# GPS layer on one Trainium2 core: the slot table's lane comparisons go from VectorE to GpSimd

## The chip, the cores and the metric

The kernel runs on 1 core of one Trainium2 chip. The metric is the device time of one execution in microseconds (us), and the median over runs is compared. The profile of one execution gives the times of instructions. The engines are called as the profile calls them: PE is TensorE (PEld its weight loads), DVE is VectorE, ACT is ScalarE, POOL is GpSimd, SP is SyncE; ACTq, POOLq and the like are an engine's sequencer or its DMA queue.

## The reference

One layer of a graph network with a mixture of experts, all in float32:

```python
xn = _layernorm(x)                                  # x: 6250 tokens x 256 channels
x = x + _L0_gnn_ref(xn, edge_index, edge_attr, ...)  # 106250 edges: relu(x[src] + edge_attr), summed by dst, MLP, norms
      + _L0_mix_ref(xn[None], ...)[0]                # linear attention
x = x + _L0_ffn_ref(_layernorm(x)[None], router_w, w1, w2, w3)[0]

# _L0_ffn_ref: 8 experts, each token goes to its best 2
logits = flat @ router_w.T
topk_probs, topk_idx = top_k(softmax(logits), 2)
gates = topk_probs / (sum(topk_probs) + 1e-9)
out = sum over the two experts e of gates[e] * w2[e] @ (silu(w1[e] @ t) * (w3[e] @ t))
```

The change touches only how the pairs (token, expert) are sorted into places for the experts.

## The kernel before, in words

The program is a row of stages, each a block at whose end all engines meet: layernorm, edges and attention, stray edges, the node MLP, the residual with the second layernorm and the router's logits, the dispatch (`dispatch_stage`, L1498), and the experts (`expert_stage`, L1701, twice: for the 53 tiles that are usual and for 3 that are seldom reached).

The dispatch gives each of the 12500 pairs a row ("slot") in a list that is ordered by expert and padded to tiles of 256 rows. It must end with two tables in SBUF, `row_of_slot` and `output_row_of_slot` (128 lanes x 114 columns; slot number = column * 128 + lane), from which the experts' gathers and scatter-adds on GpSimd read their row numbers. Its parts, by engine:

- SP loads all experts' weights (8 DMAs of 2176 KB, L1531) and waits for them.
- GpSimd makes small constants (L1536 to L1545, among them `iota_lanes`, the numbers 0 to 127 in each partition), and is then done with the stage.
- VectorE does the top two of eight, the counts and the prefix sums, and gets `row_of_pair`. From it come the pair's lane (low 7 bits, L1670) and column (the rest, L1671), as float tables of 125 partitions x 100 pairs.
- ACT issues one DMA that writes four words to each token's row (`row_extras`, L1555), and waits for its end.
- Then the slot table: the inverse of the list pair -> slot is made with matmuls. For each of the 100 pair columns one matmul multiplies a one-hot of the lane (125 x 128, `LANE`, in the trace `slot_lane_select`) with a one-hot of the column that holds the token's number (125 x 114, `COL`, in the trace `slot_column_token`), and all 100 add up in one PSUM bank (`INV`). The work goes in 20 groups of 5 pair columns, with two buffers for each operand. In each group VectorE does five `tensor_scalar` for `COL` (L1678) and one `tensor_tensor` of 640 columns for all five of `LANE` (L1679); PE waits for that and does five matmuls (L1569); from the third group on VectorE first waits until PE has read the buffer two groups back.
- Behind the groups VectorE makes `tile_expert` (L1682 to L1690), waits for the last matmul, and turns the bank into the two tables (L1692 to L1698).

Everything in a block is written out by hand, engine by engine: the order on an engine is that of the code, and semaphores are the only tie between engines. The experts' block begins for GpSimd with two memsets (L1765) and the first gathers of token rows (L1771).

Of the kernel before, what the change touches and what calls it, by code (L numbers as in the profile page):

```python
# [9 lines left out]
ALU = mybir.AluOpType  # L10
# [8 lines left out]
TR = 125  # L19
# [29 lines left out]
SLOTS = (FT + 1) * TT // 128  # L49
# [1434 lines left out]
def moe_stage(k, st):  # L1484
    W = k.sb("expert_weights", [128, NX, 2, WL], F16, st)
    te = k.sb("tile_expert", [1, FT + 1], I32, st)
    tef = k.sb("tile_expert_rows", [128, FT + 1], F32, st)
    used = k.sb("tiles_used", [1, 1], I32, st)
    k.row_of = k.sb("row_of_slot", [128, SLOTS], I32, st)
    k.sum_of = k.sb("output_row_of_slot", [128, SLOTS], I32, st)  # L1490
    with ExitStack() as low:
        dispatch_stage(k, low, W, te, tef, used)
    for lo, hi in ((0, USUAL), (USUAL, FT)):
        with ExitStack() as low:
            expert_stage(k, low, W, te, tef, used, lo, hi)


def dispatch_stage(k, st, W, te, tef, used):  # L1498
# [3 lines left out]
    nc, sb, sem, A = k.nc, k.sb, k.sem, k.A  # L1502
    two = range(2)
    GP = 5
    NG = NT * 2 // GP
    LANE = [sb(f"slot_lane_select{h}", [TR, GP, 128], F32, st) for h in two]
    COL = [sb(f"slot_column_token{h}", [TR, GP, SLOTS], F32, st) for h in two]
# [8 lines left out]
    pos, extra, ids = T("row_of_pair", [TR, NT, 2], I32), T("row_extras", [TR, NT, 4]), T("token_ids", [TR, NT], I32)  # L1516
    posf, posc, idf = T("row_of_pair_f", [TR, NT, 2]), T("column_of_pair", [TR, NT, 2], I32), T("token_ids_f", [TR, NT])
    lane, column = T("lane_of_pair_f", [TR, NT * 2]), T("column_of_pair_f", [TR, NT * 2])
    iol, spare = T("iota_lanes", [128, 128]), T("spare_rows", [128, SLOTS // 2, 2])
# [1 line left out]
    w_in = sem("expert_weights_in")  # L1521
    ready, shifted, exped, ranks, extra_done, extra_out = (sem(n) for n in (
        "route_consts", "logits_shifted", "exp_done", "ranks_full", "extras_done", "extras_out"))
    select_done, select_used = sem("slot_select_done"), sem("slot_select_used")
    INV = k.psum[0][:, 0:SLOTS]

    with nc.Block() as block:
        @block.sync
        def _(sp):
            for e in range(NX):  # L1530
                sp.dma_start(W[:, e, :, :], k.w_d[:, e, :, :]).then_inc(w_in, 16)  # L1531
            sp.wait_ge(w_in, 16 * NX)

        @block.gpsimd
        def _(pool):
            pool.memset(tri[:, :], 1.0)  # L1536
            pool.iota(back[:, :], [[-1, NX]], base=NX, channel_multiplier=0, allow_small_or_imprecise_dtypes=True).then_inc(ready, 1)
            pool.iota(iof[:, :], [[1, FT + 1]], base=0, channel_multiplier=0, allow_small_or_imprecise_dtypes=True).then_inc(ready, 1)
            pool.iota(ids[:, :], [[TR, NT]], base=0, channel_multiplier=1).then_inc(ready, 1)
            pool.iota(idf[:, :], [[TR, NT]], base=1, channel_multiplier=1, allow_small_or_imprecise_dtypes=True).then_inc(ready, 1)  # L1540
            pool.iota(iol[:, :], [[1, 128]], base=0, channel_multiplier=0, allow_small_or_imprecise_dtypes=True).then_inc(ready, 1)
            pool.iota(spare[:, :, :], [[0, SLOTS // 2], [128, 2]], base=N + 1, channel_multiplier=1,
                      allow_small_or_imprecise_dtypes=True).then_inc(ready, 1)
            pool.drain()
            pool.affine_select(out=tri[:, :], in_=tri[:, :], compare_op=ALU.is_gt, fill=0.0, base=0,  # L1545
                               pattern=[[1, TR]], channel_multiplier=-1).then_inc(ready, 1)

        @block.scalar
        def _(act):
# [8 lines left out]
        @block.tensor  # L1558
        def _(pe):
            pe.wait_ge(ready, 7)  # L1560
            pe.wait_ge(ranks, 1)
            flat = oh[:, :, :].rearrange("p t e -> p (t e)")
            pe.matmul(k.psum[6][0:TR, 0:NT * NX], tri[:, :], flat, start=True, stop=True)
            pe.matmul(k.psum[7][:, 0:NT * NX], k.ones[0:TR, :], flat, start=True, stop=True).then_inc(ranks, 1)

            for n in range(NG):
                pe.wait_ge(select_done, n + 1)
                for j in range(GP):
                    last = pe.matmul(INV, LANE[n % 2][:, j, :], COL[n % 2][:, j, :], start=n == 0 and j == 0, stop=n == NG - 1 and j == GP - 1)  # L1569
                last.then_inc(select_used, 1)  # L1570

        @block.vector
        def _(dve):
            tt, ts, red, drain = dve.tensor_tensor, dve.tensor_scalar, dve.tensor_reduce, dve.drain
# [68 lines left out]
            step, c = 1, 0  # L1643
            while step < NX:
# [4 lines left out]
                step, c = step * 2, 1 - c  # L1649
# [17 lines left out]
            ts(posc[:, :, :], pos[:, :, :], 7, None, ALU.arith_shift_right)  # L1667
            ts(pos[:, :, :], pos[:, :, :], 127, None, ALU.bitwise_and)
            drain()
            dve.tensor_copy(lane[:, :], pos[:, :, :].rearrange("p t i -> p (t i)"))  # L1670
            dve.tensor_copy(column[:, :], posc[:, :, :].rearrange("p t i -> p (t i)"))  # L1671
            drain()
            for n in range(NG):
                if n >= 2:
                    dve.wait_ge(select_used, n - 1)
                for j in range(GP):
                    c = n * GP + j
                    ts(COL[n % 2][:, j, :], iol[0:TR, 0:SLOTS], column[:, c:c + 1], idf[:, c // 2:c // 2 + 1], ALU.is_equal, ALU.mult)  # L1678
                tt(LANE[n % 2][:, :, :], iol[0:TR, :].unsqueeze(1).to_broadcast([TR, GP, 128]),  # L1679
                   lane[:, n * GP:(n + 1) * GP].unsqueeze(2).to_broadcast([TR, GP, 128]), ALU.is_equal).then_inc(select_done, 1)  # L1680

            tt(iot[:, :, :], iof[:, :].unsqueeze(2).to_broadcast([128, FT + 1, NX]),  # L1682
               ends[:, :].unsqueeze(1).to_broadcast([128, FT + 1, NX]), ALU.is_ge)
# [303 lines left out]
```

## Time and profile before

| | us |
|---|---|
| median of 3 runs | 2378.95 (2378.45 to 2395.01) |
| the profiled execution's own time | 2384.3 |
| its span (first to last instruction) | 2382.5 |
| busy in the span: PE / DVE / ACT / POOL | 1759.3 / 1178.9 / 801.6 / 1176.3 |

The profiled execution took 2384.3 us, of which the span is 2382.5; the 1.8 us around it are the launch. It is 5.35 us above the median of the runs. No engine is busy all the time: stages with different limits follow one another, so a row of the whole span says little on a change in one stage, and the rows of the stretch itself are read.

### The profile page before, as it was taken

What the parts mean: (1) busy time and instruction counts of PE and PEld (TensorE: products, weight loads), DVE (VectorE), ACT (ScalarE), POOL (GpSimd) and SP (SyncE); (2) the same over time, 40 slices, a digit from 0 to 9 for tenths busy, and PEclk for the clock granted to TensorE, in tenths of its full rate; (3) what the DMA queues carried; (4) which work ended last, traced back from release to release, by engine and by line L of the source; (5) the groups of instructions that cost most, each with busy time, mean ns of one, the idle gap of its engine ahead of it and who ended that gap; (6) DMA issues with size and microseconds to landing.
All of it is one profiled execution on the core that took longest, in us unless ns stands there. A gap on an engine that the chain in (4) does not pass through costs nothing. (4 is left out here: it accounts for less than half of the span.)

```text
span 2382.5 us, 33089 instructions
## 1 busy us (share of the span) xinstructions
PE 1759.3 (74%) x9918; PEld 1363.5 (57%) x9919; DVE 1178.9 (49%) x2737; ACT 801.6 (34%) x1613; POOL 1176.3 (49%) x1117
## 2 busy tenths in 40 slices
PE   3355666565555777567857898968479999999996
PEld 3333445443334444334534587858368888888885
DVE  7343445443444353344435556667944444444442
ACT  4222223221221232222322345844034444444442
POOL 1666666766667566666666400013024444444443
PEclk8677777776777788778878999976789999999998
DMA  7555556555555565555656445657812223222232
GB/s 241 180 166 169 187 184 203 190 183 165 184 178 168 164 220 177 174 186 194 198 176 209 159 156 188 215 164 219 298 32 44 45 46 48 47 44 44 44 46 34
DMA packets 141640, 355.83 MB, mean 149 GB/s; under 512 B 33066, under 2 KB 79305, under 8 KB 127227
## 3 DMA queue, kind: packets, MB, share of 16 engines
q0 software_dynamic: 66240, 156.59, 25.5%
q1 hardware_dynamic: 69068, 198.31, 23.5%
q10 hardware_dynamic: 6255, 0.10, 0.3%
q8 instruction: 24, 0.39, 0.1%
q14 instruction: 53, 0.43, 0.1%
HBM read 297.23 MB, written 57.68 MB: 149 GB/s over the span
## 5 line engine op out<-in xcount | busy, mean ns | idle before, releaser
L206 POOL DMA_INDIRECT gathered<-xn_rows,src_table x832 | 847.3, 1018 | 440.0 <-issue 245.7
L840 PE MATMUL bank<-edge_attr,dst_select 128*128 128x256 f32 x1664 | 469.3, 426 | 215.6 <-issue 173.2
L840 PEld LDWEIGHTS bank<-edge_attr,dst_select 128*128 128x128 f32 x1664 | 343.8, 212 | 323.4 <-issue 237.2
L1820 PE MATMUL bank<-rowsT_parts,expert_weights 128*128 128x256 f16 x3498 | 401.9, 274 | 9.8 <-issue 6.1
L1820 PEld LDWEIGHTS bank<-rowsT_parts,expert_weights 128*128 x3498 | 340.4, 98 | 57.8 <-issue 17.5
L1781 POOL DMA_INDIRECT out<-expert_out,output_row_of_slot x106 | 179.7, 1695 | 294.7 <-ACTq L1879 272.6
L655 DVE TENSOR_TENSOR edge_attr<-gathered,edge_attr 128x512 f32<-128x512 f32 x416 | 262.1, 690 | 57.0 <-DMA gathered<-xn_rows,src_table 49.3
L755 ACT ACTIVATE edge_attr<-edge_attr 128x2048 f32<-128x2048 f32 x104 | 198.7, 1910 | 219.5 <-DVE edge_attr L655 118.3
L1926 DVE SCALAR_TENSOR_TENSOR gated<-bank,silu 128x512 f32<-128x512 f32 x212 | 118.4, 558 | 181.2 <-ACT silu L1865 170.3
L1833 PE MATMUL bank<-expert_weights,gated_parts 128*128 x1802 | 205.5, 273 | 0.6 <-DVE gated_parts L1934 0.6
L1833 PEld LDWEIGHTS bank<-expert_weights,gated_parts 128*128 128x128 f16 x1802 | 176.2, 98 | 21.4 <-issue 1.1
L1934 DVE TENSOR_TENSOR gated_parts<-gated,gated_parts 128x512 f16<-128x512 f32 x212 | 120.0, 566 | 122.6 <-ACT gated_parts L1869 121.9
L675 DVE TENSOR_TENSOR key<-bank,b_k_rows 128x256 f32<-128x256 f32 (+1 forms) x49 | 20.5, 419 | 308.5 <-remote 268.6
L1865 ACT ACTIVATE silu<-bank 128x512 f32<-128x512 f32 x212 | 102.6, 484 | 187.3 <-PE bank L1820 178.0
L1869 ACT ACTIVATE gated_parts<-gated 128x512 f16<-128x512 f32 x212 | 110.7, 522 | 147.0 <-DVE gated L1926 145.4
L898 PE MATMUL bank<-kv_out_weights,key_fourth 128*128 128x256 f32 (+1 forms) x196 | 67.2, 476 | 122.3 <-issue 68.1
L647 DVE TENSOR_TENSOR dst_select<-iota_window,dst_partition 128x1024 f32<-128x1024 f32 x104 | 128.0, 1230 | 51.6 <-PE bank L840 29.5
L792 ACT ACTIVATE key_fourth<-bank 128x256 f32<-128x256 f32 (+1 forms) x49 | 18.8, 383 | 385.4 <-remote 329.3
L729 DVE SCALAR_TENSOR_TENSOR key<-bank,query_scale,rows_in 128x256 f32<-128x256 f32 (+1 forms) x49 | 23.7, 483 | 233.7 <-remote 209.2
L1771 POOL DMA_INDIRECT rows<-token_rows,row_of_slot x108 | 108.1, 1001 | 49.4 <-issue 31.9
L762 ACT ACTIVATE key_squared<-key 128x256 f32<-128x256 f32 (+1 forms) x49 | 20.4, 416 | 314.0 <-DVE key L675 257.5
L898 PEld LDWEIGHTS bank<-kv_out_weights,key_fourth 128*128 128x128 f32 (+1 forms) x196 | 44.1, 236 | 138.8 <-issue 72.0
(276 smaller groups left out, 2204.5 us busy)
## 6 DMA issues: line engine op xcount, KB each, us to landing
edge_attr<-in_edge_attr SPq DMA_DIRECT2D x104, 1024.0 KB
raw_weights<-in_L_ffn_w SPq DMA_DIRECT2D x32, 544.0 KB, 4.7
expert_weight_parts<-weight_parts SPq DMA_DIRECT2D x32, 544.0 KB, 3.1
expert_weights<-expert_weight_parts SPq DMA_DIRECT2D x8, 2176.0 KB, 24.7
gathered<-xn_rows,src_table POOLq DMA_INDIRECT x832
rows_in<-xn_rows SPq DMA_DIRECT2D x48, 128.0 KB
rows_in<-in_x SPq DMA_DIRECT2D x48, 128.0 KB
residual_rows<-key SPq DMA_DIRECT2D x48, 128.0 KB
```

Of the source, the lines that this page charges most:

```text
L206: pool.indirect_dma_start(out=rows[:, e, :], out_offset=None, in_=k.xn_d[:, :], in_offset=bass.IndirectOffsetOnAxis(ap=k.src[:, b, e:e + 1 ...
L647: dve.tensor_tensor(SEL[b % 3][:, :, :], k.iota[:, :].unsqueeze(1).to_broadcast([128, EK, WIN]), k.dstp[:, b, :].unsqueeze(2).to_broadcast ...
L655: last = dve.tensor_tensor(ea[:, e:e + ADDED, :], ga[:, e:e + ADDED, :], ea[:, e:e + ADDED, :], ALU.add)
L755: act.activation(EA[b % 3][:, :, :], EA[b % 3][:, :, :], ACT.Relu).then_inc(relu_done, 1)
L840: last = pe.matmul(WINP[j % 2][:, 0:C], SEL[j % 3][:, e, :], EA[j % 3][:, e, :], start=e == 0, stop=e == EK - 1)
L898: last = pe.matmul(TP[h][0:v, 0:C], Q2T[h][:, c, 0:v], KW[:, c, :], start=c == 0, stop=c == CB - 1)
L1781: pool.indirect_dma_start(out=k.acc_d[:, :], out_offset=bass.IndirectOffsetOnAxis(ap=k.sum_of[:, at:at + 1], axis=0), in_=YS[i % 2][:, t, ...
L1820: last = pe.matmul(bank[:, jj * TT:(jj + 1) * TT], w(e, wp, at + b * step, 128), X16[h][:, xp, b, :], start=n == 0, stop=n == 3 * CB - 1)
L1833: last = pe.matmul(YP[h][:, t * C:(t + 1) * C], G16[h][:, gp, j * TT + t * 128:j * TT + (t + 1) * 128], w(e, wp, W2S + j * C, C), start=n ...
L1869: last = act.activation(G16[h][at, 0, s * 512 + cols.start:s * 512 + cols.stop], GF[r][at, cols], ACT.Copy)
L1926: last = dve.scalar_tensor_tensor(GF[r][at, cols], (H1 if tail else H3)[r][at, cols], SG / (SX * SW), SIL[r][at, cols], ALU.mult, ALU.mult)
L1934: last = dve.tensor_tensor(low, GF[r][at, cols], G16[h][at, 0, to], ALU.subtract)
```

## The change

The lane one-hots are now made by GpSimd, with five `tensor_scalar` of 128 columns a group (100 in all), each of which compares `iota_lanes` with one column of the lane numbers as a per-partition scalar. VectorE keeps the five `COL` operations of a group. One semaphore (`slot_select_done`) becomes two, one for each operand, and PE waits for both ahead of each group. GpSimd starts when the lane numbers are there (`lane_numbers_ready`), and both GpSimd and VectorE wait, from the third group on, until PE has read the buffers of two groups back.

```diff
-    select_done, select_used = sem("slot_select_done"), sem("slot_select_used")
+    column_done, lane_ready, lane_done, select_used = (sem(n) for n in (
+        "slot_column_done", "lane_numbers_ready", "slot_lane_done", "slot_select_used"))
...
             pool.affine_select(out=tri[:, :], in_=tri[:, :], compare_op=ALU.is_gt, fill=0.0, base=0,
                                pattern=[[1, TR]], channel_multiplier=-1).then_inc(ready, 1)
+            pool.wait_ge(lane_ready, 1)
+            for n in range(NG):
+                if n >= 2:
+                    pool.wait_ge(select_used, n - 1)
+                for j in range(GP):
+                    last = pool.tensor_scalar(LANE[n % 2][:, j, :], iol[0:TR, :], lane[:, n * GP + j:n * GP + j + 1], None, ALU.is_equal)
+                last.then_inc(lane_done, 1)
...
             for n in range(NG):
-                pe.wait_ge(select_done, n + 1)
+                pe.wait_ge(lane_done, n + 1)
+                pe.wait_ge(column_done, n + 1)
                 for j in range(GP):
                     last = pe.matmul(INV, LANE[n % 2][:, j, :], COL[n % 2][:, j, :], start=n == 0 and j == 0, stop=n == NG - 1 and j == GP - 1)
                 last.then_inc(select_used, 1)
...
-            dve.tensor_copy(lane[:, :], pos[:, :, :].rearrange("p t i -> p (t i)"))
+            dve.tensor_copy(lane[:, :], pos[:, :, :].rearrange("p t i -> p (t i)")).then_inc(lane_ready, 1)
...
                 for j in range(GP):
                     c = n * GP + j
-                    ts(COL[n % 2][:, j, :], iol[0:TR, 0:SLOTS], column[:, c:c + 1], idf[:, c // 2:c // 2 + 1], ALU.is_equal, ALU.mult)
-                tt(LANE[n % 2][:, :, :], iol[0:TR, :].unsqueeze(1).to_broadcast([TR, GP, 128]),
-                   lane[:, n * GP:(n + 1) * GP].unsqueeze(2).to_broadcast([TR, GP, 128]), ALU.is_equal).then_inc(select_done, 1)
+                    last = ts(COL[n % 2][:, j, :], iol[0:TR, 0:SLOTS], column[:, c:c + 1], idf[:, c // 2:c // 2 + 1], ALU.is_equal, ALU.mult)
+                last.then_inc(column_done, 1)
```

On VectorE, before, the two kinds of operation took turns from the lane and column numbers on (the pattern of the last two rows goes on to the twentieth group):

```order
L1670 CAST lane_of_pair_f<-row_of_pair 125x100
L1671 CAST column_of_pair_f<-column_of_pair 125x100
L1678 TENSOR_SCALAR slot_column_token<-iota_lanes,column_of_pair_f,token_ids_f 125x114 x5
L1679 TENSOR_TENSOR slot_lane_select<-iota_lanes,lane_of_pair_f 125x640
L1678 TENSOR_SCALAR slot_column_token<-iota_lanes,column_of_pair_f,token_ids_f 125x114 x5
L1679 TENSOR_TENSOR slot_lane_select<-iota_lanes,lane_of_pair_f 125x640
```

Now, at the same place on VectorE (line numbers are 8 to 9 higher in the changed kernel):

```order
L1679 CAST lane_of_pair_f<-row_of_pair 125x100
L1680 CAST column_of_pair_f<-column_of_pair 125x100
L1687 TENSOR_SCALAR slot_column_token<-iota_lanes,column_of_pair_f,token_ids_f 125x114 x100
L1690 TENSOR_TENSOR tile_past<-iota_tiles,expert_ends 128x456
L1693 TENSOR_REDUCE tile_expert_rows<-tile_past 128x57
```

The 100 column operations stand in one row, with nothing between them, and the 20 operations of 640 columns are gone from VectorE.

On GpSimd, before, the stage ended with the constants, and the next rows are those of the experts:

```order
L1541 IOTA iota_lanes 128x128
L1542 IOTA spare_rows 128x114
L1545 AFFINE_SELECT earlier_partition<-earlier_partition 125x125
L1527 UNCONDITIONAL_BRANCH
L1760 UNCONDITIONAL_BRANCH
L1765 MEMSET gated_parts_0 128x2x256 x2
```

Now, at the same place on GpSimd:

```order
L1542 IOTA iota_lanes 128x128
L1543 IOTA spare_rows 128x114
L1546 AFFINE_SELECT earlier_partition<-earlier_partition 125x125
L1553 TENSOR_SCALAR slot_lane_select<-iota_lanes,lane_of_pair_f 125x128 x100
L1528 UNCONDITIONAL_BRANCH
L1768 UNCONDITIONAL_BRANCH
```

The 100 lane comparisons have come in between the stage's constants and its end.

## Rows read from the trace of the kernel before

**Rows 1.** The chain that ended last, in order of time (start us, us, what): its beginning.

```profile
1737.44 0.99 POOL gated_parts L1765 x2
...
1746.28 5.24 PE bank L1820 x24
```

**Rows 2.** Waits in 1660 to 1745 us: who for whom, us in total, times, longest.

```profile
POOL gated_parts L1765 <- POOLq L1527: 68.9, 1, 68.9
...
PE bank L1569 <- DVE slot_lane_select L1679: 25.3, 18, 14.8
```

**Rows 3.** Groups by line and shape, 1693.5 to 1737.3 us: busy, mean ns | idle before.

```profile
L1569 PE MATMUL bank<-slot_column_token,slot_lane_select 125*128 125x114 f32 x200 | 29.2, 298 | 25.4 <-DVE slot_lane_select L1679 25.3
L1678 DVE TENSOR_SCALAR slot_column_token<-iota_lanes,column_of_pair_f,token_ids_f 125x114 f32<-125x114 f32 x100 | 26.7, 336 | 0.7 <-PE bank L1569 0.6
...
L1679 DVE TENSOR_TENSOR slot_lane_select<-iota_lanes,lane_of_pair_f 125x640 f32<-125x640 f32 x20 | 16.4, 820 | 0.0
```

**Rows 4.** Timeline: the table's first groups and one later group (start us, us, engine).

```profile
1693.30 0.21 DVE L1670 CAST lane_of_pair_f<-row_of_pair 125x100 f32<-125x100 int32 x1
...
1693.71 1.33 DVE L1678 TENSOR_SCALAR slot_column_token<-iota_lanes,column_of_pair_f,token_ids_f 125x114 f32<-125x114 f32 x5
...
1695.83 6.01 PE L1569 MATMUL bank<-slot_column_token,slot_lane_select 125*128 125x114 f32 x30 [14.82 <-DVE slot_lane_select L1679]
...
1701.63 0.82 DVE L1679 TENSOR_TENSOR slot_lane_select<-iota_lanes,lane_of_pair_f 125x640 f32<-125x640 f32 x1
1702.37 1.33 DVE L1678 TENSOR_SCALAR slot_column_token<-iota_lanes,column_of_pair_f,token_ids_f 125x114 f32<-125x114 f32 x5
...
1702.50 1.37 PE L1569 MATMUL bank<-slot_column_token,slot_lane_select 125*128 125x114 f32 x10 [0.66 <-DVE slot_lane_select L1679]
1703.61 0.82 DVE L1679 TENSOR_TENSOR slot_lane_select<-iota_lanes,lane_of_pair_f 125x640 f32<-125x640 f32 x1
```

**Rows 5.** Timeline: the end of the table and of the stage.

```profile
1733.33 0.82 DVE L1679 TENSOR_TENSOR slot_lane_select<-iota_lanes,lane_of_pair_f 125x640 f32<-125x640 f32 x1
1734.07 0.62 DVE L1682 TENSOR_TENSOR tile_past<-iota_tiles,expert_ends 128x456 f32<-128x456 f32 x1
...
1734.20 1.37 PE L1569 MATMUL bank<-slot_column_token,slot_lane_select 125*128 125x114 f32 x10 [0.61 <-DVE slot_lane_select L1679]
...
1735.90 0.25 DVE L1692 TENSOR_SCALAR token_of_slot<-bank 128x114 f32<-128x114 f32 x1
...
1737.44 0.99 POOL L1765 MEMSET gated_parts<- 128x512 f16 x2 [68.89 <-POOLq L1527]
```

**Rows 6.** GpSimd's groups by line and shape, whole span: busy, mean ns of one.

```profile
L1542 POOL IOTA spare_rows<- 128x114 f32 x1 | 0.8, 757 | 0.0
...
L1545 POOL TENSOR_SCALAR_AFFINE_SELECT earlier_partition<-earlier_partition 125x125 f32<-125x125 f32 x1 | 0.3, 297 | 0.2 <-issue 0.2
...
L1541 POOL IOTA iota_lanes<- 128x128 f32 x1 | 0.2, 235 | 0.0
```

**Rows 7.** VectorE's groups by line and shape, whole span: busy, mean ns of one.

```profile
L1480 DVE TENSOR_SCALAR tokens<-residual_in,ln_mv,ln_std 125x256 f32<-125x256 f32 x50 | 17.0, 408 | 1.3
...
L1914 DVE TENSOR_SCALAR gate_terms<-rows,tile_expert_rows 128x2 f32<-128x2 f32 x54 | 12.0, 222 | 0.0
...
L1913 DVE TENSOR_TENSOR gate_terms<-rows 128x2 f32<-128x2 f32 x54 | 8.1, 151 | 0.0
```

**Rows 8.** Stretches: us, busy PE, PEld, DVE, ACT, POOL, then PEclk, DMA share, GB/s.

```profile
1693.70:1700.00 6.30, 4.17 (x19) 4.17 (x20) 5.70 (x18) 0.00 (x0) 0.00 (x0) 0.50 1.01 430
1700.00:1730.00 30.00, 20.89 (x153) 18.03 (x151) 30.00 (x91) 0.00 (x0) 0.00 (x0) 1.00 0.57 140
1720.00:1722.00 2.00, 1.37 (x10) 1.19 (x10) 2.00 (x7) 0.00 (x0) 0.00 (x0) 1.00 0.59 7
1722.00:1724.00 2.00, 1.37 (x10) 1.19 (x10) 2.00 (x7) 0.00 (x0) 0.00 (x0) 1.00 0.30 3
1724.00:1726.00 2.00, 1.37 (x10) 1.19 (x10) 2.00 (x7) 0.00 (x0) 0.00 (x0) 1.00 0.01 4
```

## The prediction

> **What bounds the kernel now.** I read the chain that ended last first, and looked for the place where the change sits. The part of the chain that the trace gives begins with GpSimd's first work for the experts, two memsets at 1737.44 us, and runs from there over the experts' matmuls to the end [rows 1]. So whatever delays or advances that memset moves the whole rest of the program one for one. The list of waits says what the memset waited for: 68.9 us in one piece for the meeting of the engines at the end of the dispatch [rows 2]. GpSimd is idle through the slot table, and any work given to it there takes nothing from anybody's engine time.
>
> Who is late at that meeting? The timeline of the end shows it [rows 5]: the last lane operation begins at 1733.33 us, the last five matmuls run from 1734.20 to 1735.57, VectorE reads the bank at 1735.90, and the memset follows at 1737.44. The slot table is on the path. Within it the groups by line show VectorE with no idle time to speak of (0.7 us ahead of the column operations, 0.0 ahead of the lane operations), while PE sat idle 25.4 us, 25.3 of them for the lane operation [rows 3]. VectorE paces the table.
>
> The beat is read from the timeline: one lane operation begins at 1701.63, the next at 1703.61, a period of 1.98 us [rows 4]. Of it the five column operations take 1703.61 - 1702.37 = 1.24 us and the lane operation the other 0.74 (1702.37 - 1701.63). PE's share is 1.37 us a group at full clock. In the first 6.3 us the granted clock was 0.50, the lower level (1.2 GHz), and three groups took 6.01 us, 2.0 each [rows 4, 8]; behind that it was 1.00 [rows 8].
>
> The second thing that a block's end needs is the DMAs. Their share of the engines is 0.59 in 1720 to 1722 us, 0.30 in 1722 to 1724 and 0.01 behind that [rows 8]: the last transfer of the stage ends near 1724, some 12 us ahead of the table. That is the floor under any gain here. The last lane operation ended at 1733.33 + 0.82 = 1734.15, VectorE read the bank at 1735.90; if that were at 1724.2, 11.7 us would be saved, 0.5% of the time, and no more.
>
> **The change, part by part.** *Removed:* 20 lane operations on VectorE, 0.74 us of the beat each, 14.8 us in sum. VectorE is left with 1.24 us a group, less than PE's 1.37, so VectorE no longer sets the pace by its own work.
>
> *Added:* 100 lane comparisons on GpSimd, 5 a group. The trace has no such operation on GpSimd, so I bound it. The nearest row is the affine select of 125x125, which also reads float32 from SBUF, compares and writes it: 297 ns [rows 6]. The comparison has a lane number per partition to fetch besides. What that costs is seen only on VectorE: two operations on 128x2, one of them with a per-partition number, take 222 and 151 ns, so 71 ns [rows 7]. That makes 0.37 us. From below: a constant of 128x128 that reads nothing takes 235 ns [rows 6], 1.18 us a group, which is less than PE needs. From above: the slowest operation of such a size, the constant of 128x114 made in two levels, takes 757 ns [rows 6], 3.79 us a group. I take 0.37, since the affine select is the same kind of work on the same columns: 5 x 0.37 = 1.85 us a group.
>
> *Moved together:* GpSimd's comparisons now run beside VectorE's column operations. The trace has no stretch in which both work on SBUF data without a pause, so this cost is bounded too. At the lower end it is nothing. At the upper end the two take turns, and a group costs both: 1.85 + 1.24 = 3.09 us. In between lies what the column operations need the memory for. Two operations of the same form, 256 and 114 columns, take 408 and 336 ns [rows 3, 7], so 72 ns for 142 columns, 0.51 ns each; a column operation streams for 114 x 0.51 = 58 ns of the 248 (1.24 / 5) that it has in the beat, and is otherwise setting up. I take that middle: each comparison is held up by one such stream, 5 x 0.058 = 0.29 us a group. The new beat is 1.85 + 0.29 = 2.14 us, against 1.98.
>
> The Trainium skill has a rule on this (SBUF — State Buffer, section "Who interferes with whom"): a VectorE operation that streams one input through both of its ports, as `tensor_scalar` can, shares a pair of ports with GpSimd as a lock, and the second one is held until the first is done with its whole instruction. Rows 3 and 7 agree as far as they go: 0.51 ns a column is twice as fast as the lane operation with its two inputs, whose 640 columns took 820 ns. By the rule read strictly, a group costs 3.09 us; by the rows of one engine alone it costs 1.85. No row here shows both engines at once.
>
> *Waits.* PE waits for two semaphores in place of one; the second is there early, as VectorE's part is shorter, so it costs nothing. GpSimd's own wait from the third group on is for matmuls that ended long before: a comparison group ends, PE starts 0.05 us later (before: 1701.63 + 0.82 = 1702.45 to 1702.50 [rows 4]) and needs 1.37 us, and GpSimd is 2.14 us on with the next group by then. If that cover goes (a comparison under 0.3 us) PE sets the pace, and the gain is capped by the floor. Behind GpSimd's comparisons nothing is queued but the memsets of the next stage, which wait for the meeting anyway; no DMA is behind them. VectorE, far ahead, is held to two groups in front of PE, and does the tile table (from 1734.07 before [rows 5]) during the last groups, beside PE's last matmuls as now.
>
> *Sum.* The lane numbers are ready at 1693.30 + 0.21 = 1693.51 [rows 4]; GpSimd starts at about 1693.6. 20 x 2.14 = 42.8 us later, at 1736.4, the last group is ready; PE needs 0.05 + 1.37, and VectorE reads the bank near 1737.9, where it did so at 1735.90. The first three groups at the lower clock take PE 2.0 each and hide behind 2.14. So +2.0 us: 2384.3 + 2.0 = 2386.3 us for an execution like the profiled one, and 2378.95 + 2.0 = 2381.0 on the median, 0.1% slower, which no measurement would tell from nothing. (About 1%, 23.8 us, is what a measurement of this kernel can tell from no change.)
>
> **The rivals.** *PE paces (faster, little).* The comparisons take 0.25 us or less and the engines do not disturb each other. Then PE starts at 1693.6 + 1.18 + 0.05 = 1694.8, does three groups in 6.0 us and 17 in 17 x 1.37 = 23.3, ends at 1724.1, at the floor: -11.7 us, 2367 us. For it: the rows of constants at 235 ns [rows 6]. Against it: the affine select, which already needs 297 ns without a number to fetch.
>
> *The two engines take turns.* Beat 3.09 us, 20 x 3.09 = 61.8, last group at 1755.4, +21.0 us: 2400 us, 0.9% slower, just within the bound; from a comparison of 0.40 us on ((3.23 - 1.24) / 5, the bound's beat worked out below) it is over it. For it: the column operations stream two columns at a time, so they do use more of the memory's paths than one. Against it: they stream only 58 of their 248 ns. By the skill's rule above this is the case to be expected when either side holds the ports for its whole instruction.
>
> *A comparison is slow on GpSimd (slower).* At GpSimd's comparisons the price decides alone: at 757 ns a comparison the beat is 3.79 us, 20 x 3.79 = 75.8, the last group is ready at 1769.4, VectorE reads the bank 1.5 us later, +35.0 us: 2414 us. By the same sum the time changes by 20 x beat - 40.8 us, so it crosses +1% at a beat of (23.8 + 40.8) / 20 = 3.23 us: 0.65 us an operation, or 0.59 with the small disturbance. For it: the row of 757 ns, which shows that columns of the same count can cost three times as much there [rows 6]. Against it: that row is a two-level pattern, and the comparison walks 128 neighbours as the 235 and 297 ns rows do.
>
> *It does less than it says.* GpSimd's first operation of this kind could cost a start of its own, once; the trace's first affine select shows 0.2 us of idle time ahead of it [rows 6], so this is small against the rest.
>
> **How the numbers follow.** My forecast (beat 1.8 to 2.6 us, -5 to +11 us) gets 0.45; PE pacing 0.13; taking turns 0.20, of which a third is over the bound, as 0.40 us is close to 0.37; the slow comparison 0.22, of which 0.15 is beyond 1%. Faster by over 1% is shut out by the floor: 0.01 for what I can't see. Slower by over 1%: 0.07 + 0.15 = 0.22. Within 1%: 0.77. The range goes from the PE-paced end, 2367, to the upper bound of one comparison, 2414; the likeliest case's own range is 2374 to 2392.
>
> **What would show it.** In the profile of the changed kernel: GpSimd's comparisons at about 0.37 us and 100 of them in some 43 us; the beat of PE's groups at 2.14; PE's idle time charged to the lane operation, not the column one; VectorE idle for PE between its groups; the column operations somewhat longer than 336 ns or not. The memset at 1737.44 moves by as much as the time does. The forecast is wrong if the comparisons take over 0.6 us, if the column operations grow to several times their length, or if the last transfer of the stage, not the table, ends the block.

## The result, and the profile after

The changed kernel is slower by 0.8%: median 2404.17 us over 16 runs against 2384.21 us of the kernel before over 16 runs, ratio 1.0084 with a 95% interval of 1.0058 to 1.0111, which is 20 us. (The 2378.95 us of the prediction are the median of the first three of those runs of before.) So the change is slower, clear of the noise, while the interval reaches to both sides of the 1% that the chances were worked out for.

The chain that ended last begins again with GpSimd's memsets for the experts, as in [rows 1], now at 1765.71 us:

```profile
1765.71 0.99 POOL gated_parts L1773 x2
```

The list of waits in 1660 to 1775 us (who for whom, us in total, times, longest) answers [rows 2]:

```profile
DVE slot_column_token L1687 <- PE bank L1578: 25.1, 18, 2.5
...
PE bank L1578 <- POOL slot_lane_select L1553: 24.0, 20, 15.6
...
POOL gated_parts L1773 <- POOLq L1528: 4.4, 1, 4.4
```

PE waits for GpSimd in each of the 20 groups (before, for VectorE in 18), and VectorE waits for PE. GpSimd, idle for 68.9 us in one piece before, now waits 25.1 us for the lane numbers and 4.4 us at the end. The groups by line and shape in 1702.5 to 1770 us (busy, mean ns | idle before) answer [rows 3]:

```profile
L1553 POOL TENSOR_SCALAR slot_lane_select<-iota_lanes,lane_of_pair_f 125x128 f32<-125x128 f32 x100 | 58.5, 623 | 25.1 <-DVE lane_of_pair_f L1679 25.1
L1578 PE MATMUL bank<-slot_column_token,slot_lane_select 125*128 125x114 f32 x200 | 49.6, 435 | 24.0 <-POOL slot_lane_select L1553 24.0
...
L1687 DVE TENSOR_SCALAR slot_column_token<-iota_lanes,column_of_pair_f,token_ids_f 125x114 f32<-125x114 f32 x100 | 31.2, 387 | 25.2 <-PE bank L1578 25.1
```

The 100 comparisons keep GpSimd busy for 58.5 us without a gap: 0.585 us each, where the prediction had 0.37 and, with the disturbance, 0.43. (The mean of 623 ns is the length of one; their records overlap, so the pace is the busy time over the count.) The beat is in the timeline (start us, us, engine), which answers [rows 4]:

```profile
1702.50 0.21 DVE L1679 CAST lane_of_pair_f<-row_of_pair 125x100 f32<-125x100 int32 x1
...
1705.82 2.48 PE L1578 MATMUL bank<-slot_column_token,slot_lane_select 125*128 125x114 f32 x10 [15.61 <-POOL slot_lane_select L1553]
1708.34 1.57 DVE L1687 TENSOR_SCALAR slot_column_token<-iota_lanes,column_of_pair_f,token_ids_f 125x114 f32<-125x114 f32 x5 [2.49 <-PE bank L1578]
...
1708.72 2.48 PE L1578 MATMUL bank<-slot_column_token,slot_lane_select 125*128 125x114 f32 x10 [0.42 <-POOL slot_lane_select L1553]
...
1711.62 2.48 PE L1578 MATMUL bank<-slot_column_token,slot_lane_select 125*128 125x114 f32 x10 [0.42 <-POOL slot_lane_select L1553]
```

PE's groups follow each other at 2.90 us (1708.72 to 1711.62), five comparisons of 0.58, against 1.98 before. The end of the table, as in [rows 5], with one GpSimd comparison of the last group:

```profile
1759.08 1.07 POOL L1553 TENSOR_SCALAR slot_lane_select<-iota_lanes,lane_of_pair_f 125x128 f32<-125x128 f32 x1
1759.13 0.63 DVE L1690 TENSOR_TENSOR tile_past<-iota_tiles,expert_ends 128x456 f32<-128x456 f32 x1
...
1761.36 2.48 PE L1578 MATMUL bank<-slot_column_token,slot_lane_select 125*128 125x114 f32 x10 [0.86 <-POOL slot_lane_select L1553]
1763.88 0.28 DVE L1700 TENSOR_SCALAR token_of_slot<-bank 128x114 f32<-128x114 f32 x1 [2.71 <-PE bank L1578]
...
1765.71 0.99 POOL L1773 MEMSET gated_parts<- 128x512 f16 x2 [4.40 <-POOLq L1528]
```

The last group alone came later than the beat, 3.34 us behind the one before it (1758.02 to 1761.36): one of its comparisons lasted 1.07 us, beside VectorE's two-input operation for the tile table (1759.13).

The measure for everything below is the stretch from the lane numbers (the CAST row) to that memset: 1702.50 to 1765.71, 63.21 us; before, 1693.30 to 1737.44, 44.14. The 19.07 us between them, part by part: the table from its first to its last operand took 58.49 us (1702.82 to 1761.31, GpSimd's 100 in one row) against 40.44 (1693.71 to 1734.15), +18.05; from the last operand to the reading of the bank 2.57 us (1761.31 to 1763.88) against 1.75 (1734.15 to 1735.90), +0.82; the start -0.09; from the reading to the memset 1.83 against 1.54, +0.29. The spans of the two profiled executions differ by 27.1 us, but 9.2 of these lie ahead of the lane numbers (1702.50 against 1693.30), where the kernels do the same work, and behind the memset the changed one is 1.2 us shorter. The stretch, not the span, shows what the change did, and its 19.1 us agree with the 20 of the medians.

### The profile page after: what moved, and what is told of

Read it like the earlier page. It is cut to its first block and busy times, and to the rows that moved or that the text cites. A ratio compares the mean times of both kernels' runs of the same rounds, so it can differ in the third digit from the quotient of the medians.

```text
span 2409.6 us, 33189 instructions
## 1 busy us (share of the span) xinstructions
PE 1772.7 (74%) x9918; PEld 1375.8 (57%) x9919; DVE 1170.9 (49%) x2717; ACT 800.5 (33%) x1613; POOL 1239.2 (51%) x1217
## 5 line engine op out<-in xcount | busy, mean ns | idle before, releaser
L840 PE MATMUL bank<-edge_attr,dst_select 128*128 128x256 f32 x1664 | 455.1, 418 | 188.6 <-issue 163.1
L840 PEld LDWEIGHTS bank<-edge_attr,dst_select 128*128 128x128 f32 x1664 | 336.0, 208 | 294.0 <-issue 219.3
L854 PE MATMUL bank<-row_scaled,key_squared 128*128 128x257 f32 (+1 forms) x196 | 63.6, 453 | 88.9 <-issue 46.3
```

The lines of the kernel that those rows point to most:

```text
L840: last = pe.matmul(WINP[j % 2][:, 0:C], SEL[j % 3][:, e, :], EA[j % 3][:, e, :], start=e == 0, stop=e == EK - 1)
```

## The experiments

The question was why a comparison takes 0.585 us. Theory A: it is slow on GpSimd by itself. Theory B: it is the 0.37 us of the prediction, and VectorE's column operations hold it up.

**A price list.** The kernel before, with blocks of bare operations ahead of the dispatch (ten of each on GpSimd alone, then both engines at once):

```diff
+    with nc.Block() as block:
+        @block.gpsimd
+        def _(pool):
+            for i, (h, j) in enumerate(places):
+                pool.tensor_scalar(LANE[h][:, j, :], IOL, ONE(i), None, ALU.is_equal)
+            pool.drain()
...
+    with nc.Block() as block:
+        @block.gpsimd
+        def _(pool):
+            for i in range(20):
...
+        @block.vector
+        def _(dve):
+            for i in range(40):
+                h, j = places[i % 10]
+                dve.tensor_scalar(COL[h][:, j, :], iol[0:TR, 0:SLOTS], column[:, i:i + 1], idf[:, i:i + 1], ALU.is_equal, ALU.mult)
```

> The kernel before, with extra blocks ahead of the dispatch in which the operations are measured by themselves; their outputs are overwritten later. First block, GpSimd alone, ten of each: the comparison of 125x128 with a number per partition; the same with the number in the instruction; the same on 64 and on 8 columns; a product in place of the comparison; a plain copy; the comparison with a second operation. Then VectorE's column operations alone, then both engines at once, then GpSimd beside a two-input operation of VectorE. Theory A (the comparison itself is slow on GpSimd): alone it begins every 0.58 us, as in the changed kernel, and the beat beside VectorE's column operations is the same 0.58. Theory B (it is the 0.37 us of the prediction, and VectorE's column operations hold it up by 0.2): 0.37 alone, 0.58 beside them. Under A the list says where the 0.58 go: by the affine select's slope (297 ns at 125 columns, 185 at 8) 128 columns cost about 0.12 us, so 64 columns should save 0.06 us; if the number per partition is the dear part, the form with the number in the instruction falls to 0.3 us; if comparing is, the product does. VectorE's column operation: 0.25 us alone, 0.31 beside GpSimd (1.57 us for five in the changed kernel). Beside the two-input operation a GpSimd comparison should wait for it: up to 1.0 us.

GpSimd's timeline (start us, us for all of the row):

```profile
1676.03 5.85 POOL L1544 TENSOR_SCALAR slot_lane_select<-iota_lanes,lane_of_pair_f 125x128 f32<-125x128 f32 x10 [0.44 <-PEq L1540]
1682.05 5.55 POOL L1547 TENSOR_SCALAR slot_lane_select<-iota_lanes 125x128 f32<-125x128 f32 x10 [0.16 <-issue]
1687.77 4.16 POOL L1550 TENSOR_SCALAR slot_lane_select<-iota_lanes,lane_of_pair_f 125x64 f32<-125x64 f32 x10 [0.17 <-issue]
1692.09 2.89 POOL L1553 TENSOR_SCALAR slot_lane_select<-iota_lanes,lane_of_pair_f 125x8 f32<-125x8 f32 x10 [0.16 <-issue]
1695.14 5.85 POOL L1556 TENSOR_SCALAR slot_lane_select<-iota_lanes,lane_of_pair_f 125x128 f32<-125x128 f32 x10 [0.16 <-issue]
1701.14 2.43 POOL L1559 COPY slot_lane_select<-iota_lanes 125x128 f32<-125x128 f32 x10 [0.15 <-issue]
1703.75 7.78 POOL L1562 TENSOR_SCALAR slot_lane_select<-iota_lanes,lane_of_pair_f 125x128 f32<-125x128 f32 x10 [0.18 <-issue]
1720.25 5.88 POOL L1579 TENSOR_SCALAR slot_lane_select<-iota_lanes,lane_of_pair_f 125x128 f32<-125x128 f32 x10 [8.72 <-ACTq L1574]
```

In order: the comparison with a number per partition 0.585 us; the number in the instruction 0.555; 64 columns 0.416; 8 columns 0.289; a product in place of the comparison 0.585; a plain copy 0.243; a second operation on top 0.778; and, in the last row, the comparison beside VectorE's column operations, 0.588. Theory B is out: alone or beside VectorE's column operations, a comparison of 128 columns takes the same. The number per partition costs 0.03 us, and comparing in place of multiplying costs nothing; the columns cost (0.585 - 0.289) / 120 = 2.5 ns each, on top of some 0.27 us. VectorE pays for the company instead. Its column operations alone (first row) and beside GpSimd (second row):

```profile
1711.94 7.92 DVE L1570 TENSOR_SCALAR slot_column_token<-iota_lanes,column_of_pair_f,token_ids_f 125x114 f32<-125x114 f32 x30 [48.77 <-PEq L1540]
1720.24 12.02 DVE L1587 TENSOR_SCALAR slot_column_token<-iota_lanes,column_of_pair_f,token_ids_f 125x114 f32<-125x114 f32 x40 [0.37 <-PEq L1565]
```

0.26 us alone, 0.30 beside. A two-input operation of VectorE is another matter. In the last block GpSimd's comparisons run beside ten operations of 570 columns, the last of which end at 1735.97 + 4.50 = 1740.47. Of GpSimd's first ten, six begin before that and four behind it:

```profile
1732.64 8.21 POOL L1596 TENSOR_SCALAR slot_lane_select<-iota_lanes,lane_of_pair_f 125x128 f32<-125x128 f32 x6 [0.46 <-ACTq L1591]
1740.83 2.34 POOL L1596 TENSOR_SCALAR slot_lane_select<-iota_lanes,lane_of_pair_f 125x128 f32<-125x128 f32 x4
```

```profile
1735.97 4.50 DVE L1603 TENSOR_TENSOR slot_column_token<-iota_lanes,lane_of_pair_f 125x570 f32<-125x570 f32 x6 [0.43 <-issue]
```

1.37 us a comparison beside them, 0.58 after them.

**The suspected cost alone made larger**, in the changed kernel: each comparison cut in two.

```diff
-                    last = pool.tensor_scalar(LANE[n % 2][:, j, :], iol[0:TR, :], ...)
+                    for at in (slice(0, 64), slice(64, 128)):
+                        last = pool.tensor_scalar(LANE[n % 2][:, j, at], iol[0:TR, at], ...)
```

> The changed kernel with each lane comparison on GpSimd cut into two of 64 columns, so that the suspected cost alone grows. By the price list 64 columns take 0.42 us (4.16 for ten) and 128 take 0.585. Theory A (GpSimd's own rate sets the beat): 10 x 0.42 = 4.2 us a group against 2.90, 84 us for the table, the stretch from the lane numbers to the experts' memset 63.2 + 25 to 26 = 89 us. Theory B (VectorE's column operations hold the comparisons up): twice the operations, each with the same hold-up, 0.37 falling to 0.31 for half the columns plus 0.2: over 5 us a group, the stretch over 105 us.

```profile
1708.54 86.28 POOL L1554 TENSOR_SCALAR slot_lane_select<-iota_lanes,lane_of_pair_f 125x64 f32<-125x64 f32 x200 [25.09 <-DVE lane_of_pair_f L1680]
1799.21 0.99 POOL L1774 MEMSET gated_parts<- 128x512 f16 x2 [4.40 <-POOLq L1528]
```

0.43 us each, and a stretch of 91.0 us (the lane numbers at 1708.22) where theory A said 89 and B over 105, in this one execution. The stretch grew by 27.8 us, GpSimd's busy time by 27.8 (86.3 against 58.5): its rate sets the stretch one for one. The 0.43 is an average. Most halves take 0.41 us, as in the price list; some of those beside VectorE's burst of five column operations take more. Three that run alone, VectorE's burst, and two beside it:

```profile
1727.14 1.25 POOL L1554 TENSOR_SCALAR slot_lane_select<-iota_lanes,lane_of_pair_f 125x64 f32<-125x64 f32 x3
...
1728.51 1.40 DVE L1688 TENSOR_SCALAR slot_column_token<-iota_lanes,column_of_pair_f,token_ids_f 125x114 f32<-125x114 f32 x5 [2.80 <-PE bank L1579]
...
1729.19 1.02 POOL L1554 TENSOR_SCALAR slot_lane_select<-iota_lanes,lane_of_pair_f 125x64 f32<-125x64 f32 x2
```

About 0.50 us each against 0.41: so comparisons of 64 columns are held up a little by VectorE's column operations, which those of 128 are not. This is most of what the run lies above theory A; why the two widths differ stays open.

**Fewer comparisons on GpSimd.** VectorE keeps three (or two) of the five lane columns of a group, in one operation behind its column operations:

```diff
-                for j in range(GP):
+                for j in range(ON_POOL):
                     last = pool.tensor_scalar(LANE[n % 2][:, j, :], ...)
...
-                last.then_inc(column_done, 1)
+                tt(LANE[n % 2][:, ON_POOL:GP, :], iol[0:TR, :].unsqueeze(1).to_broadcast([TR, GP - ON_POOL, 128]),
+                   lane[:, n * GP + ON_POOL:(n + 1) * GP].unsqueeze(2).to_broadcast(...), ALU.is_equal).then_inc(column_done, 1)
```

> The changed kernel, but only two of five lane columns are compared on GpSimd; VectorE does the other three in one operation of 384 columns behind its column operations. Theory A: GpSimd needs 2 x 0.58 = 1.17 us a group, VectorE 1.24 + 0.47 = 1.71 (384 columns at 1.04 ns less than the 640 in 0.74 us): beat 1.7 to 1.85, table 35 to 37 us, some 4 us faster than the kernel before in the stretch from the lane numbers to the experts' first memset (44.1 us there, 63.2 in the changed kernel). Theory B: GpSimd, now beside a VectorE that never pauses, is held up throughout: over 0.8 us a comparison, and VectorE's two-input operation waits too; beat 2.0 or more, no faster than before.

> The same with three of five lane columns on GpSimd and an operation of 256 columns on VectorE. Theory A: GpSimd 3 x 0.58 = 1.75 us a group, VectorE 1.24 + 0.34 = 1.58: beat 1.75 to 1.9, GpSimd sets the pace. Theory B: over 2.4 us.

With two on GpSimd the beat is 1.85 us, at the upper edge of what theory A gave, and the stretch 41.8 us, 2.3 less than before rather than 4. One group in the timeline:

```profile
1735.64 1.31 POOL L1554 TENSOR_SCALAR slot_lane_select<-iota_lanes,lane_of_pair_f 125x128 f32<-125x128 f32 x2 [0.54 <-PE bank L1579]
1735.82 1.46 DVE L1688 TENSOR_SCALAR slot_column_token<-iota_lanes,column_of_pair_f,token_ids_f 125x114 f32<-125x114 f32 x5
...
1736.04 1.34 PE L1579 MATMUL bank<-slot_column_token,slot_lane_select 125*128 125x114 f32 x10 [0.51 <-DVE slot_lane_select L1689]
1737.20 0.55 DVE L1689 TENSOR_TENSOR slot_lane_select<-iota_lanes,lane_of_pair_f 125x384 f32<-125x384 f32 x1
1737.48 1.31 POOL L1554 TENSOR_SCALAR slot_lane_select<-iota_lanes,lane_of_pair_f 125x128 f32<-125x128 f32 x2 [0.54 <-PE bank L1579]
```

VectorE's five column operations last 1.46 us beside GpSimd, 1.33 without it [rows 4]: the 0.13 us by which the beat misses 1.71. PE waits for VectorE here. The whole time is not to be told from before: ratio 0.9977, interval 0.9944 to 1.0010. With three on GpSimd, in a single execution, the stretch is 42.5 us and GpSimd, 38.1 us for 60 comparisons, 0.635 each, sets a beat of 1.9, the upper end of theory A's 1.75 to 1.9.

**VectorE relieved further.** The token's number is multiplied into the lane one-hot, so that all five column one-hots become one two-input operation:

```diff
+                    last = pool.tensor_scalar(LANE[n % 2][:, j, :], iol[0:TR, :], lane[...], idf[...], ALU.is_equal, ALU.mult)
...
+                    ts(LANE[n % 2][:, j, :], iol[0:TR, :], lane[:, c:c + 1], idf[:, c // 2:c // 2 + 1], ALU.is_equal, ALU.mult)
+                tt(COL[n % 2][:, :, :], iol[0:TR, 0:SLOTS].unsqueeze(1).to_broadcast([TR, GP, SLOTS]),
+                   column[:, n * GP:(n + 1) * GP].unsqueeze(2).to_broadcast([TR, GP, SLOTS]), ALU.is_equal).then_inc(column_done, 1)
```

> The token's number goes into the lane one-hot (comparison and product in one operation, two on GpSimd and three on VectorE), and VectorE makes all five column one-hots of a group in one two-input operation of 570 columns. Theory A: VectorE 3 x 0.26 + 0.67 = 1.45 us a group, GpSimd 2 x 0.6 to 0.7 = 1.2 to 1.4, PE 1.37 at full clock: beat 1.45 to 1.6, table 30 to 33 us, the stretch 34 to 37 us against 44.1 before, at most the 12 us of the floor. Theory B: GpSimd waits for the two-input operation in each group and sets the pace, beat 1.9 or more.

The expectation of theory A missed, and that of B (here a wait for VectorE's two-input operation) came out: GpSimd sets the beat.

```profile
1718.07 34.27 POOL L1554 TENSOR_SCALAR slot_lane_select<-iota_lanes,lane_of_pair_f,token_ids_f 125x128 f32<-125x128 f32 x32 [0.43 <-PE bank L1579]
```

1.07 us an operation, 2.14 a group; the stretch is 47.3 us, 3.2 more than before (whole time 1.0021, interval 0.9997 to 1.0045). There are two reasons. With a second operation the form takes 0.78 us alone in the price list, not 0.6 to 0.7; and beside VectorE's two-input operation it is held up. One group shows both, the first operation clear of it and the second beside it:

```profile
1729.63 0.79 POOL L1554 TENSOR_SCALAR slot_lane_select<-iota_lanes,lane_of_pair_f,token_ids_f 125x128 f32<-125x128 f32 x1
1730.40 1.42 POOL L1554 TENSOR_SCALAR slot_lane_select<-iota_lanes,lane_of_pair_f,token_ids_f 125x128 f32<-125x128 f32 x1
1730.58 0.74 DVE L1689 TENSOR_TENSOR slot_column_token<-iota_lanes,column_of_pair_f 125x570 f32<-125x570 f32 x1
```

Two operations of 0.78 alone would have stayed within theory A's beat of 1.45 to 1.6 us, so the hold-up is the larger part of the miss.

**Without GpSimd.** ScalarE, idle in this stage, makes two or three of five lane columns as relu(1 - |lane - column|):

```diff
...
+            for n in range(NG):
+                if n >= 2:
+                    act.wait_ge(select_used, n - 1)
+                for j in range(ON_ACT):
+                    c = n * GP + j
+                    act.activation(LANE[n % 2][:, j, :], iol[0:TR, :], ACT.Abs, scale=-1.0, bias=lane[:, c:c + 1])
+                act.drain()
+                act.activation(LANE[n % 2][:, 0:ON_ACT, :], LANE[n % 2][:, 0:ON_ACT, :], ACT.Relu, scale=-1.0, bias=k.ones[0:TR, 0:1]).then_inc(lane_done, 1)
...
```

> GpSimd is left out; ScalarE, idle in this stage, makes two of five lane columns a group as relu(1 - |lane - column|), which is the same one-hot for whole numbers: two Abs of 128 columns and one Relu over 256. VectorE does the other three in an operation of 384 columns. If the split gains because VectorE is relieved and loses where GpSimd holds its column operations up (0.295 us each beside GpSimd in the price list, 0.260 alone), then without GpSimd the beat is VectorE's 1.24 + 0.47 = 1.71 us, against 1.85 with two columns on GpSimd and 1.98 before; the stretch 39 to 40 us. If ScalarE is too slow (over 0.57 us an operation) its three operations set the beat. The whole time: 4 to 5 us less than before, 0.2%, hardly to be told from nothing.

> The same with three of five lane columns on ScalarE (three Abs, one Relu over 384 columns) and 256 columns on VectorE: VectorE 1.24 + 0.34 = 1.58 us, ScalarE some 1.5 us: beat 1.6, the stretch 37 to 38 us, 6 to 7 us less than before, 0.3%. If ScalarE needs over 0.4 us an operation it sets the beat, above 1.6.

One group with three on ScalarE:

```profile
1752.27 0.99 ACT L1565 ACTIVATE slot_lane_select<-iota_lanes,lane_of_pair_f 125x128 f32<-125x128 f32 x3
1752.27 1.33 DVE L1691 TENSOR_SCALAR slot_column_token<-iota_lanes,column_of_pair_f,token_ids_f 125x114 f32<-125x114 f32 x5
...
1752.50 1.34 PE L1582 MATMUL bank<-slot_column_token,slot_lane_select 125*128 125x114 f32 x10 [0.27 <-DVE slot_lane_select L1692]
1753.32 0.61 ACT L1567 ACTIVATE slot_lane_select<-slot_lane_select,ones 125x384 f32<-125x384 f32 x1
1753.52 0.42 DVE L1692 TENSOR_TENSOR slot_lane_select<-iota_lanes,lane_of_pair_f 125x256 f32<-125x256 f32 x1
```

Beats of 1.72 and 1.6 us, as worked out; VectorE's column operations are back at 1.33. The stretches:

| kernel | lane numbers | memset | stretch, us | whole time against before |
|---|---|---|---|---|
| before | 1693.30 | 1737.44 | 44.1 | |
| five on GpSimd (the change) | 1702.50 | 1765.71 | 63.2 | 1.0084 [1.0058, 1.0111] |
| two on GpSimd | 1714.03 | 1755.83 | 41.8 | 0.9977 [0.9944, 1.0010] |
| two on ScalarE | 1703.16 | 1742.69 | 39.5 | 0.9990 [0.9967, 1.0012] |
| three on ScalarE | 1721.46 | 1758.85 | 37.4 | 0.9983 [0.9960, 1.0006] |

Each ratio is against the runs of the kernel before in the same set of runs (medians 2384.21 us for the change, 2399.47 and 2398.79 us for the splits with GpSimd and with ScalarE), so only the stretches are compared across the rows, one execution each. The last is 6.8 us shorter than before in the stretch, 0.28% of the time. The whole times don't show it apart from nothing: the place where the stage starts alone moves by 28 us between these executions.

## Why the prediction was right or wrong

The measured +0.84% lies in the range and within the 1% that got a chance of 0.77, but the likeliest case, a beat of 2.14 us and +2.0 us (at most +11), did not happen. That the time stayed under 1% is luck and not the likeliest case's merit: its beat of 2.14 us came out as 2.90, and by the prediction's own working 1% is crossed at 3.23. By its own steps:

- *Where the change sits.* Right. GpSimd's memset moved with the table, and nothing behind it gave time back or took any beyond 1.2 us.
- *What is removed.* Right: VectorE was left with less work than the beat, and spent 25.1 us waiting for PE. As it no longer set the pace, that saved nothing.
- *The price of a comparison: wrong, and this is the step that failed.* I took 0.37 us from the affine select and a fetch of 71 ns; it is 0.585. The fetch was the lesser part (0.03 us). The affine select was the wrong neighbour: at 125 and 8 columns it takes 297 [rows 6] and 185 ns, some 1.0 ns a column, the comparison 2.5. The bounds, 235 and 757 ns, held the true value; the nearest row was chosen by what the operation does, and the price list shows that this does not set the price (a product costs the same, a copy 0.243 us). Before, at 8 columns:

```profile
L345 POOL TENSOR_SCALAR_AFFINE_SELECT dst_in_window<-dst_in_window 128x8 f32<-128x8 f32 x1 | 0.2, 185 | 5.4 <-DVE dst_in_window L421 5.4
```

- *The disturbance: wrong in size and in direction.* I gave each comparison 58 ns from VectorE's streams. It is 3 ns (0.588 against 0.585); VectorE is the one held up, 0.04 us an operation, and had the time to spare. The two misses pull against each other: 100 x 0.215 us too little for the price, 100 x 0.055 too much for the disturbance. The two-input operation for the tile table, which the prediction placed in the last groups at no cost to GpSimd, did hold one comparison up (1.07 us).
- *The first groups hide behind the beat, PE needs 1.37 at the end.* Half wrong. The row of three groups in 6.01 us [rows 4] was read as 2.0 each at the lower clock, but the third was at the higher one already; the first alone took 2.48 us, as each does in the changed kernel, and that would not hide behind 2.14:

```profile
1695.83 2.48 PE L1569 MATMUL bank<-slot_column_token,slot_lane_select 125*128 125x114 f32 x10 [14.82 <-DVE slot_lane_select L1679]
```

PE's granted clock stayed at the lower level for the whole table, a term that I left out:

```profile
1702.80:1766.00 63.20, 49.63 (x200) 44.17 (x200) 34.21 (x111) 0.00 (x0) 58.78 (x101) 0.50 0.37 109
```

(a stretch, busy PE, PEld, DVE, ACT, POOL, then PEclk 0.50, DMA share and GB/s). Before, PE ran three groups back to back and was at 1.00 from 1700 us on [rows 4, 8]; here it worked 2.48 us and paused 0.42 in each group, and stayed at 0.50. Under a beat of 2.90 that is hidden, save for the last five matmuls, 2.48 us in place of 1.37. Of these 1.11 us, 0.82 show at the end, as VectorE before read the bank 0.33 us behind PE's end (1735.57 to 1735.90) and now 0.04.
- *The sum.* With the right price it holds: 20 x 5 x 0.585 - 40.8 = +17.7 us by the prediction's own formula, 19.1 measured, the rest being the slow last matmuls and the end of the stage. (By the same formula the likeliest case's own range ends at 2390 us, not 2392.)
- *The rivals.* The one whose time came out, both engines taking turns (+21 us), had the wrong mechanism, so its nearness is chance; the price list shows no turns. The one whose mechanism came out, a comparison slow on GpSimd, had the right formula and a size of 0.757 in place of 0.585. The floor under a gain, near 1724 us and so some 31 us behind the lane numbers, was never touched: the shortest variant read the bank 35.9 us behind them (1721.46 to 1757.31).

By the rule that the prediction cites (the Trainium skill, SBUF — State Buffer, section "Who interferes with whom"), one side blocks the other for a whole instruction when VectorE streams one input through both of its ports. These runs do not show that: beside 40 such operations GpSimd's comparisons of 128 columns did not slow down, those of 64 in the run with halves went from 0.41 to some 0.50 us, and VectorE's operations from 0.26 to 0.30, where full turns would have cost 3.09 us a group. The same section of the Trainium skill says that a VectorE instruction with two SBUF inputs contends with a GpSimd instruction that reads SBUF. The price list agrees, with 1.37 against 0.58 us.

## What to carry to other kernels

Before an operation goes to an idle engine, price it there by a row of the same instruction form, not by one that does a similar thing; where the trace has none, a block of ten bare operations of each form settles it in one execution, alone and beside the engine that it will run with. An engine that is idle helps only with as much work as it does within the beat: five comparisons of 0.585 us a group lost 19 us in the stretch, two won 2, and the split is worked out from the two engines' prices. For a stage of 2% read the stage's own stretch, as the whole time moves more than that stage can give.

## What was not expected of the hardware

- On GpSimd an operation with a scalar operand costs 0.27 us and 2.5 ns a column (8, 64 and 128 float32 columns: 0.289, 0.416, 0.585 us), whether the scalar comes from SBUF or the instruction (0.555) and whether it compares or multiplies; a copy of the same 128 columns takes 0.243. The Trainium skill (GPSIMD Engine Reference, section "4.1 Engine selection") calls one-input work there roughly line-rate. The form with a scalar does not agree, at 2.5 ns a column against 0.51 for VectorE's [rows 3, 7], and the measurement decides; the copy was run at one width only, which shows no rate.
- Beside each other, VectorE's one-input column operations lose 0.04 us each and GpSimd's comparisons of 128 columns nothing (those of 64 columns up to 0.09); beside VectorE's two-input operations of 570 columns GpSimd's comparison goes from 0.58 to 1.37 us.
- TensorE, working 2.48 us and pausing 0.42 in each group, was granted the lower clock level for the whole 63 us of the table; before, where the first groups followed each other without such a pause, it was granted the higher one from the third on (1.00 from 1700 us [rows 8]).
